# Narrow scores of a fused attention and feed-forward kernel from upper and lower float16 parts, with the keys staged in two portions

### Which function is being tuned?

```python
kv_c = kv @ W_kvc                      # 128 wide, shared by the heads
q_c = q @ W_dq                         # 192 wide
q_nope, q_rope = q_c @ W_uq, rope(q_c @ W_qr)       # 16 heads of 128 and 64
k_nope, v = kv_c @ W_uk, kv_c @ W_uv
k_rope = rope(kv_c @ W_kr)
scores = (q_nope . k_nope + q_rope . k_rope) * scale
attn = softmax(where(in_window, scores, -1e30))
x = x + (attn @ v).reshape(b, lq, H * HD) @ W_o
x = x + ffn(layernorm(x))              # gate, val and out, each with rounded inputs and ternary weights
```

### What was edited?

Each score becomes a sum of float16 products: upper query by upper key, upper by lower, and lower by a third key tile, which is the upper key times a negative factor that undoes the scaling of the lower query. Per pair of heads that is six products of 96 columns and three of 192. ScalarE writes the upper query parts (`ql_out`, `rope_high`), VectorE the lower ones (`latent_low`, `rope_low`). The keys of the next tile are prepared in a staging area: upper parts and masks in group 0 (`stage_keys`), lower parts in group 2 (`stage_low`), the third tile on GpSimd (`third_keys`), and one copy in group 3 (`take_keys`). The rotary projection moves ahead of the latent one, `p_high` moves behind `ol_high`, and the factors of all parts are formed once before the first tile.

```diff
+halves = win[:, 0:2 * LK].bitcast(F16)
+keys, staged = halves[:, 0:9 * NARROW], halves[:, 9 * NARROW:18 * NARROW]
+kk, st_kk = (k[:, 0:3 * NARROW].rearrange("p (s k) -> p s k", s=3) for k in (keys, staged))
+kr3, st_kr = (k[:, 3 * NARROW:].rearrange("p (s n k) -> p s n k", s=3, n=2) for k in (keys, staged))
+factors = sb("factors", [P, 16])
+um, iu, w1, w2, qsc, lsc, nkn, sexp, nsexp, i34, u1i, nk12 = (factors[:, n:n + 1] for n in range(12))
+rk, rk4 = factors[:, 12:14], factors[:, 14:16]
...
+q16 = [q[:, :, :].rearrange("p h n -> p (h n)").bitcast(F16).rearrange("p (s h n) -> p s h n", s=2, h=GH) for q in ql]
+qr16 = [q[:, :, :].rearrange("p h n -> p (h n)").bitcast(F16).rearrange("p (s h n) -> p s h n", s=2, h=GH // 2) for q in qrt]
...
         def turn_keys(i):
 
             pe.wait_ge(S["qc_ready"], i + 1)
-            for w in range(W):
-                mm = nc.tensor.transpose(ps_prep[0:KB, w * P:(w + 1) * P], kwin[:, w * KB:(w + 1) * KB], identf[:, :])
+            if W == 1:
+                for n in range(2):
+                    mm = nc.tensor.transpose(ps_prep[0:KB, 0:P].bitcast(F16)[:, n * P:(n + 1) * P], kk[:, n, :], identh[:, :])
+            else:
+                for w in range(W):
+                    mm = nc.tensor.transpose(ps_prep[:, w * P:(w + 1) * P], kwin[:, w * P:(w + 1) * P], identf[:, :])
             mm.then_inc(S["kt_done"], 1)
...
         def project(i, g):
 
             G = i * NG + g
             pe.wait_ge(S["qc_ready"], i + 1)
+            wait(pe, S["rope_ab"], G)
+            for j in range(GH // 2):
+                c = g * GH // 2 + j
+                o = ps_qb[:, j * P:(j + 1) * P]
+                for w, q in ((0, 0), (0, 1), (1, 0)):
+                    nc.tensor.matmul(o, qr1[:, w, c, :], qcs[:, 0, q, :], start=(w + q == 0), stop=False)
+                nc.tensor.matmul(o, qr2h[:, c, :], qcs[:, 1, 1, :], start=False, stop=False)
+                mm = nc.tensor.matmul(o, qr2l[:, c % 4, :], qcs[:, 1 + c // 4, 0, :], start=False, stop=True)
+            mm.then_inc(S["qr_done"], 1)
             wait(pe, S["ql_ready"], G)
             for j in range(GH):
                 h = g * GH + j
...
             mm.then_inc(S["ql_done"], 1)
-            wait(pe, S["rope_ab"], G)
-            for j in range(GH // 2):
-                c = g * GH // 2 + j
...
 
         def scores(i, u):
             U, g, s = i * NU + u, u // W, u % W
...
             bk = ps_s[u % 2]
             nc.tensor.matmul(bk[:, 0:HU * KW], identb[:, :], mask[:, :].unsqueeze(1).to_broadcast([P, HU, KW]),
                              start=True, stop=False)
-            pair = min(2, HU)
             for j in range(HU):
                 hh = s * HU + j
-                nc.tensor.matmul(bk[:, j * KW:(j + 1) * KW], ql[g % 2][:, hh, :], kwin[:, :], start=False, stop=False)
-                if j % pair == pair - 1:
-                    mm = nc.tensor.matmul(bk[:, (j + 1 - pair) * KW:(j + 1) * KW], qrt[g % 2][:, hh // 2, :],
-                                          krz[:, hh % 2 + 1 - pair:hh % 2 + 1, :], start=False, stop=(j == HU - 1))
+                o = bk[:, j * KW:(j + 1) * KW]
+                if W > 1:
+                    nc.tensor.matmul(o, ql[g % 2][:, hh, :], kwin[:, :], start=False, stop=False)
+                    mm = nc.tensor.matmul(o, qrt[g % 2][:, hh // 2, :], krz[:, hh % 2, :], start=False, stop=(j == HU - 1))
+                    continue
+                for q, k in ((0, 0), (0, 1), (1, 2)):
+                    nc.tensor.matmul(o, q16[g % 2][:, q, hh, :], kk[:, k, :], start=False, stop=False)
+                if j % 2:
+                    for q, k in ((0, 0), (0, 1), (1, 2)):
+                        mm = nc.tensor.matmul(bk[:, (j - 1) * KW:(j + 1) * KW], qr16[g % 2][:, q, hh // 2, :],
+                                              kr3[:, k, :, :], start=False, stop=(j == HU - 1 and q == 1))
             mm.then_inc(S["sc_done"], 1)
...
         def keys_out(i):
             act.wait_ge(S["kt_done"], i + 1)
             wait(act, S["pv_done"], i * NU)
-            nc.scalar.activation(kvwin[:, 0, :, :], ps_prep[0:KB, 0:W * P].rearrange("p (w n) -> p w n", w=W),
-                                 ACT.Identity, scale=up[0:KB, 4:5]).then_inc(S["kv_hi"], 1)
+            if W == 1:
+                nc.scalar.copy(kvwin[:, :, 0, :], ps_prep[0:KB, 0:P].bitcast(F16).rearrange("p (s n) -> p s n", s=2)).then_inc(S["kv_ready"], 1)
+            else:
+                nc.scalar.activation(kvwin[:, 0, :, :], ps_prep[:, 0:W * P].rearrange("p (w n) -> p w n", w=W),
+                                     ACT.Identity, scale=up[:, 4:5]).then_inc(S["kv_hi"], 1)
 
         def ql_out(i, g):
             G = i * NG + g
             act.wait_ge(S["ql_done"], G + 1)
             wait(act, S["sc_done"], (G - 1) * W)
-            nc.scalar.activation(ql[g % 2][:, :, :], ps_qa[:, :].rearrange("p (h n) -> p h n", h=GH),
-                                 ACT.Identity, scale=undo[:, 1:2]).then_inc(S["ql_ready"], 1)
+            latent = ps_qa[:, :].rearrange("p (h n) -> p h n", h=GH)
+            if W > 1:
+                nc.scalar.activation(ql[g % 2][:, :, :], latent, ACT.Identity, scale=undo[:, 1:2]).then_inc(S["ql_ready"], 1)
+                return
+            nc.scalar.activation(q16[g % 2][:, 0, :, :], latent, ACT.Identity, scale=qsc).then_inc(S["lat_hi"], 1)
+
+        def rope_high(i, g):
+
+            G = i * NG + g
+            act.wait_ge(S["rope_sum"], G + 1)
+            wait(act, S["sc_done"], G - 1)
+            nc.scalar.activation(qr16[g % 2][:, 0, :, :], tA[:, :, :], ACT.Identity, scale=1.0 / LOW).then_inc(S["rope_hi"], 1)
 
         def probsT_out(U):
             act.wait_ge(S["pt_done"], U + 1)
...
                     for j in range(HU):
                         ins = nc.scalar.activation(pr[u % 2][:, j * KW:(j + 1) * KW], ps_s[u % 2][:, j * KW:(j + 1) * KW], ACT.Exp,
-                                                   scale=SCALE, bias=nm[u % 2][:, j:j + 1], accum_out=sm[u % 2][:, j:j + 1])
+                                                   scale=sexp, bias=nm[u % 2][:, j:j + 1], accum_out=sm[u % 2][:, j:j + 1])
                     ins.then_inc(S["exp_done"], 1)
...
                         ql_out(i, g + 1)
                     elif not last:
                         ql_out(i + 1, 0)
+                    if W == 1 and g < NG - 1:
+                        rope_high(i, g + 1)
+                    elif W == 1 and not last:
+                        rope_high(i + 1, 0)
                     if g == 2 and not last:
                         q_out(i + 1)
...
-                p_high(U, u % 2)
                 if u == 0:
                     keys_out(i)
                 if not (first and u == 0):
                     ol_high(U - 1, (u - 1) % 2)
+                p_high(U, u % 2)
                 if u == W and not last:
...
         def rope_add(i, g):
             G = i * NG + g
             pool.wait_ge(S["rope_ab"], G + 1)
+            if W == 1:
+                nc.gpsimd.tensor_tensor(tA[:, :, :], tA[:, :, :], tB[:, :, :], ALU.add).then_inc(S["rope_sum"], 1)
+                return
             wait(pool, S["sc_done"], (G - 1) * W)
             nc.gpsimd.tensor_tensor(qrt[g % 2][:, :, :], tA[:, :, :], tB[:, :, :], ALU.add).then_inc(S["qr_ready"], 1)
+
+        def third_keys(i):
+
+            pool.wait_ge(S["key_hi"], 3 * i + 3)
+            nc.gpsimd.tensor_tensor(st_kk[:, 2, :], st_kk[:, 0, :], nkn.to_broadcast([P, NARROW]), ALU.mult).then_inc(S["key_third"], 1)
+            nc.gpsimd.tensor_tensor(st_kr[:, 2, :, :], st_kr[:, 0, :, :], nk12.unsqueeze(1).to_broadcast([P, 2, NARROW]),
+                                    ALU.mult).then_inc(S["key_third"], 1)
 
         def tile(i, last=False):
...
                     inv_std(i + 1, S["veps_done"], S["rstd_ready"])
                     gather_cs(i + 1)
-
+                if W == 1 and u == 2 and not last:
+                    third_keys(i + 1)
+
+        if W == 1:
+            pool.wait_ge(S["score_scale"], 1)
+            third_keys(0)
         rope_add(0, 0)
         tile(0)
...
         ins.then_inc(S["qc_ready"], 1)
+
+    def score_factors():
+
+        tt, ts = nc.vector.tensor_tensor, nc.vector.tensor_scalar
+        tt(um, up[:, 1:2], up[:, 2:3], ALU.min)
+        tt(iu, inv[:, 1:2], inv[:, 2:3], ALU.max)
+        tt(i34, inv[:, 3:4], inv[:, 4:5], ALU.mult)
+        nc.vector.memset(nk12, -1.0 / LOW)
+        stepped(ts(rk, rows_of[:, :], up[:, 4:5], None, ALU.mult))
+        tt(w1, um, inv[:, 1:2], ALU.mult)
+        tt(w2, um, inv[:, 2:3], ALU.mult)
+        tt(u1i, up[:, 1:2], iu, ALU.mult)
+        tt(i34, i34, iu, ALU.mult)
+        stepped(ts(rk4, rows_of[:, :], iu, inv[:, 3:4], ALU.mult, ALU.mult))
+        ts(qsc, w1, 1.0 / LOW, None, ALU.mult)
+        ts(nkn, w1, -1.0 / LOW, None, ALU.mult)
+        ts(lsc, u1i, LOW, None, ALU.mult)
+        stepped(ts(sexp, i34, SCALE * LOW, 1e-25, ALU.mult, ALU.max))
```

(100 more changed lines are left out.)

### What did one profiled run look like?

How to read it: one execution, slowest core, us unless ns; L and a number is a source line. 1 busy time by engine, 2 the same in 40 slices (tenths; PEclk the granted TensorE clock), 3 DMA queues, 4 the chain that set the end, 5 groups by cost and what they waited for, 6 DMA issues and landing times.

```text
span 818.4 us, 17637 instructions
## 1 busy us (share of the span) xinstructions
PE 761.4 (93%) x6042; PEld 505.5 (62%) x6042; DVE 494.9 (60%) x1276; ACT 530.7 (65%) x1208; POOL 218.4 (27%) x377
## 2 busy tenths in 40 slices
PE   4866899999999999899999999999879999999995
PEld 1344477787787777677777777787534444444442
DVE  6665755556555556556556555565638777777762
ACT  0655676676666666587787777787826566666562
POOL 2062033223123133132232232222212233233331
PEclk9986999999999999999999999999999999999999
DMA  9964010210211211202202202202000000000000
GB/s 311 367 203 163 1 65 28 78 54 36 77 40 49 77 29 60 77 11 83 77 6 83 77 6 83 77 7 78 14 1 14 14 26 26 13 26 13 26 26 26
DMA packets 21841, 51.73 MB, mean 63 GB/s; under 512 B 4144, under 2 KB 7344, under 8 KB 21680
## 3 DMA queue, kind: packets, MB, share of 16 engines
q1 hardware_dynamic: 18480, 40.84, 14.1%
q0 software_dynamic: 3328, 10.49, 4.0%
HBM read 47.08 MB, written 4.19 MB: 63 GB/s over the span
## 4 chain that ended last, share of the span: by engine, by line
PE 87%; DVE 4%; issue 2%; POOL 2%; SPq 2%; ACT 1%; DMA 1%; DVEq 0%; POOLq 0%; ACTq 0%
PE bank L510 20%; PE bank L590 13%; PE bank L478 7%; PE bank L608 6%; PE bank L480 6%; PE bank L449 5%; PE bank L499 5%; PE bank L384 4%; PE bank L488 4%; PE bank L458 3%; PE bank L451 2%; PE bank L450 2%; PE bank L423 2%; PE bank L599 2%; PE bank L585 1%
## 5 line engine op out<-in xcount | busy, mean ns | idle before, releaser
L510 PE MATMUL bank<-vo,win 128*128 128x512 f16 x768 | 178.0, 382 | 2.4 <-DVE win L1267 2.4
L960 POOL TENSOR_TENSOR qrt<-tA,tB 128x256 f32<-128x256 f32 x64 | 46.4, 725 | 382.5 <-DVE tB L1260 382.5
L510 PEld LDWEIGHTS bank<-vo,win 128*128 128x128 f16 x768 | 75.2, 98 | 95.2 <-DVE win L1267 3.4
L1279 DVE TENSOR_TENSOR psplit<-pr_all,psplit 128x384 f16<-128x384 f32 x64 | 35.8, 559 | 139.5 <-ACT psplit L760 139.5
L590 PE MATMUL bank<-tern,xnT 128*128 128x512 bf16 x512 | 116.1, 380 | 0.0
L748 ACT COPY pt_sb<-bank 96x1024 f16<-96x1024 f16 x64 | 64.4, 1007 | 65.7 <-PE bank L488 65.5
L786 ACT ACTIVATE pr_all<-bank,nm 128x96 f32<-128x96 f32 x256 | 82.9, 335 | 3.7 <-DVE nm L1292 3.6
L590 PEld LDWEIGHTS bank<-tern,xnT 128*128 128x128 bf16 x512 | 47.5, 98 | 60.1 <-issue 7.2
L478 PEld LDWEIGHTS bank<-win,ql 128*128 128x128 f32 x512 | 73.8, 191 | 5.5
L449 PE MATMUL bank<-qcs,projw 128*128 128x128 f16 x768 | 74.9, 220 | 0.2
L478 PE MATMUL bank<-win,ql 128*128 128x96 f32 x512 | 74.4, 268 | 0.0
(11 more groups left out here) (212 smaller groups left out, 1588.3 us busy)
## 6 DMA issues: line engine op xcount, KB each, us to landing
stage<-in_gate SPq DMA_DIRECT2D x16, 512.0 KB, 3.5
stage<-in_val SPq DMA_DIRECT2D x16, 512.0 KB, 4.4
stage<-in_outw SPq DMA_DIRECT2D x16, 512.0 KB, 5.2
vo<-in_ctxT SPq DMA_DIRECT2D x4, 1024.0 KB, 10.1
tern<-in_wo SPq DMA_DIRECT2D x1, 4096.0 KB, 24.7
stage<-in_uqT SPq DMA_DIRECT2D x1, 1536.0 KB, 13.9
x_all<-in_itok SPq DMA_DIRECT2D x1, 1024.0 KB, 4.4
win<-in_qr SPq DMA_DIRECT2D x1, 768.0 KB, 8.6
```

The costliest lines, as they stand in the source:

```text
L510: mm = nc.tensor.matmul(ps_out[:, :], ol[u % 2][:, q, j, :], vo[:, h, w, :], start=(h + w + q == 0), stop=(h == H - 1 and w == 1))
```

### How fast was the old version?

| what | value |
|---|---|
| median of three runs | 821.42 us |
| profiled execution, its own time | 820.23 us |
| its span in the trace | 818.4 us |
| mean granted clock of TensorE | 0.981 |
| TensorE busy | 761.4 us, 93% |
| ScalarE busy | 530.7 us, 65% |
| VectorE busy | 494.9 us, 60% |
| GpSimd busy | 218.4 us, 27% |
| share of TensorE in the chain that ended last | 87% |
| TensorE busy between 100 and 500 us | 394.0 of 400 us |
| two key products by `rows_of` (L1242) | 0.44 us |
| 512-column output products (L510), 768 of them | 178.0 us |

### Faster or slower?

Change in run time: +1.8%.

The changed kernel takes 836.2 us, the median of four runs (836.04 to 836.58), against 822.12 us for the kernel before in the same comparison (820.38 to 823.29). The ratio is 1.0177, with a 95% interval of 1.0158 to 1.0195: 14 us slower, outside the range of the prediction.

What follows compares the result with a forecast made beforehand. TensorE's own work, plus any wait newly reaching it, was taken to set the time. Saving 24.8 us less 14.6 (query chain), 5.8 (group 3) and 2.5 (start) left 1.9 us: 819.5 us, range 808 to 832 us.

Steps and rivals of the forecast that it cites:

- The scores' own saving: Score products of a pair of heads on TensorE: 0.58 us instead of 0.77 us, saving 0.19 us a pair, 24.8 us over 128.
- lower edge of its range: 808 us, if the next queries' chain is shorter than read or 96-column products take 0.04 us.
- The query chain grows: Next tile's queries through ScalarE and VectorE, group 2: ol_high and stage_low add 0.97 us in 15 tiles, 14.6 us.
- the shorter scores of group 3 hide behind this chain: Group 3: the scores' saving is lost behind the next queries' chain, 0.39 x 15 = 5.8 us given back.
- VectorE and ScalarE have room for the new lower parts in the other groups: Groups other than group 2's query chain: low query parts ready about 1 us before the next scores.
- strongest way to a slower time: Each of 64 groups: low query parts (1.1 us more VectorE) delay row maximum and probabilities; TensorE waits 0.2 us more: 832 us.
- The start: Before the first tile: factors, one more square and longer staging, where VectorE holds up the output products, cost about 2.5 us.
- TensorE was never idle from about 100 to 570 us: Kernel before the change: TensorE's own work sets the time there, and so does any wait that newly reaches it.

### Why was the prediction wrong?

The prediction was 819.5 us with a range of 808 to 832 us; 836.2 us was measured, 1.8% above the kernel before. The main cause is that work was put into the serial part of each group on ScalarE and VectorE at the places where the probabilities and the next queries wait for it. Its largest piece is the order on ScalarE: with the upper probabilities ahead of the upper outputs again, and nothing else changed, the kernel took 822.5 us, 13.7 us less. With the lower keys moved out from between the lower probabilities and the next row maximum it took 827.6 us, 8.6 us less, and with the exponentials' scale as a constant 832.2 us, 4.0 us less. With all three edits it took 801.8 us, 34.4 us less. Waits that end at nearly the same time hide each other, so the sum of the three alone is smaller (26.3 us). The kernels with the constant scale have another softmax temperature than the reference's and serve for timing only. Point by point:

- The scores' own saving was right in kind and too small. The prediction took a 96-column product at the 0.056 us of one of 128 columns, "because its weights are still 128 columns". Six such products took 0.26 us, 0.043 us each, though each loads 128 columns of weights. A pair saved 0.26 us and not 0.19 us, all pairs 34 us and not 24.8 us. The prediction had set 0.04 us for the lower edge of its range, 808 us; this came true, and the time rose all the same. The Trainium skill, TensorE: Matmul & The Clock Gate, section "Back-to-back issue gap", gives N / 2.4 + 2.5 ns at the higher clock as the gap of an isolated product, an estimate of 42.5 ns for 96 columns, and about 81 ns for each product of 128 columns in a stream with weight loads. The trace has the first in such a stream, 43 ns at 96 columns and 56 ns at 128, and not the second; the measurement decides.
- The query chain grows: this was right in its mechanism and its place. 0.97 us was forecast and 1.16 us measured, from the transposes of the next queries to the projection. The pieces that were mis-sized are the lower keys, 0.69 us against 0.55 us, and the upper outputs, 0.47 us against 0.40 us. (The two terms add up to 0.95 us and not 0.97 us, and the row that the lower keys were scaled from, 0.44 us for two operations, gives 0.66 us for three.) TensorE then waited 20.2 us in 15 tiles for it.
- That the shorter scores of group 3 hide behind this chain is true, but not the whole of it. By the chain alone a tile would have become 3 x 0.53 - 1.16 = 0.43 us shorter. It became 0.69 us longer.
- The failed step is the sentence "VectorE and ScalarE have room for the new lower parts in the other groups", with the lower query parts ready about 1 us before the next scores. It was argued from the idle time of the engines and from when the query parts are ready, not from when the probabilities are. Against TensorE's own work groups 0 to 2 lost 0.30, 0.18 and 0.62 us a tile, 1.1 us together. At the end of group 0 TensorE waited 0.15 us for the lower query parts that should have had 1 us to spare, and this loss went with the constant scale, at which group 0 took 6.64 us. The wait in groups 1 and 2 was for the lower probabilities, and the cause is the order on ScalarE: with the upper probabilities ahead of the upper outputs again, group 1 lost nothing and group 2 0.09 us. I had counted these 0.4 us in the query chain only, though they stand in every group.
- Not in the prediction at all: the exponentials became 0.09 us longer, because their scale comes from a tile. The diff shows it in one line, and with a constant scale they took 337 ns again. It costs ScalarE 24 us and the kernel 4.0 us when alone, in group 0; groups 1 to 3 became no shorter without it. The Trainium skill, ScalarE: Activation LUTs, section "What ACT_TABLE_LOAD costs", says that each operand read through a pointer adds about 93 ns to an activation. The trace agrees: 427 against 335 ns.
- A second bound of group 3 was missed: the row maximum stands behind the lower queries on VectorE, and from it run the exponentials and then the new lower query parts, which the next scores wait for. Before the change this path had slack, since the queries needed no lower parts. With the lower keys moved from ahead of the lower queries to behind them, the projection's wait fell by 0.68 us, group 3 by 0.2 us, and the median stayed at 836.15 us (four runs, 832.5 to 837.3 us). Moved ahead of the lower probabilities, into a gap of 2.83 us, the same work gave 8.6 us, and group 3 went from 8.34 to 7.65 us. With the other two edits in place the kernel took 811.1 us with the lower keys behind the lower queries and 801.8 us with them ahead of the lower probabilities.
- The prediction's strongest way to a slower time, a row maximum delayed by 0.2 us in each group by the lower query parts, gave 832 us, which is near the measured time. This nearness is in part luck. The delay exists, but mainly once per tile and from the lower keys, not from the lower query parts in every group: with all three edits the groups 0 to 2 of tiles 1 to 6 were within 0.15 us of TensorE's own work, with all of those lower parts still in place.
- The start: 2.5 us were forecast, and the staging took 2.4 us more of VectorE there, while TensorE's wait for the lower output products grew by 2.1 us. The factors cost nothing that the end saw: VectorE formed them in a gap, and its next operation started at 68.00 us against 67.93 us. The first tile lost more than the others (30.70 us against 28.74 us before).
- That TensorE was never idle from about 100 to 570 us in the kernel before is not quite so: between 100 and 560 us it waited 5.9 us in four places. None of them is in a steady tile, so nothing in the forecast hangs on it.

What stays open: the first tile lost 4.1 us and the last one 2.7 us (its first three groups) against their lengths of before less 0.53 us a group. In the first tile TensorE waited 4.2 us for lower query parts, where it had waited 3.5 us for the rotary queries before, and 1.6 us for the lower probabilities and the next queries; in the last one's three groups 1.8 us for lower query parts and lower probabilities. No run took this further. The shortest kernel still waits 0.5 us a tile for the lower part of the next queries, and its tile is 0.68 us longer than TensorE's own work (29.54 against 28.86 us). No run took away the new lower query parts, put the rotary projection back behind the latent one, or had the first two edits without the constant scale.

### What carries over to other kernels?

When the bounding engine's work shrinks, every value that crosses the other engines must arrive earlier by as much; list for each group the chain to each value that it waits for, with its slack before the change, and count every inserted operation on each chain that it stands on. The idle share of an engine says nothing of this: VectorE was idle for 31% of the span, and 0.69 us of small operations still cost 0.69 us a tile behind the lower probabilities and nothing that a group's length shows ahead of them. Put preparatory work ahead of an operation that the engine waits at, not behind it, and where moving work to one place gives nothing, try a second place before the work itself is blamed. An operand that turns from a constant into a tile changes the price of the instruction.

### What did the runs show of the hardware?

- Float16 products of 96 columns, each with its own load of 128 columns of weights, start every 0.043 us, and those of 192 columns every 0.083 us, while the records of their weight loads take 98 ns each: the loads overlapped with the products and with each other. The four float32 records of 96 columns of a pair of heads took 0.42 us in the kernel before (from 304.35 to 304.77 us), so a head's three float16 products cost 0.13 us against 0.21 us.
- A scale read from a tile made an exponential of 96 columns 0.09 us longer (335 to 427 ns), and with a constant it came back to 337 ns.
- Two traces of kernels with the same code ahead of the first scores began these at 96.22 us (constant scale) and 100.06 us (the changed kernel). TensorE's granted clock differed there. One stretch of the table by stretches (engines' busy us and instructions, granted clock, share of the DMA, GB/s), of the changed kernel and then of the one with the constant scale:

```profile
60.00:68.00 8.00, 8.00 (x30) 5.78 (x29) 6.15 (x24) 3.81 (x7) 6.17 (x7) 0.50 0.68 196
```

```profile
60.00:68.00 8.00, 5.58 (x32) 3.87 (x31) 6.39 (x23) 5.59 (x12) 5.29 (x6) 0.89 0.82 258
```

  TensorE did about the same number of products in it, in 8.00 us at 0.50 and in 5.58 us at 0.89. Differences of a few us at the start of a single trace are therefore no finding on the code; the lengths of the tiles are.
